# Cutting causal attention's diagonal chunks down to the columns that the mask leaves

## The diff under test

`qlo` is the first of the 512 query columns that a masked chunk `m = c - 8j` can reach: 128 times `m // 2`. Score and value matmuls of such a chunk work on the columns from `qlo` on only, and the mask multiplications on the 128 columns from `qlo` on; the mask tensor shrinks to one 128x128 block a chunk. The exponential is not changed: it still goes over all 1024 columns, those that hold older values too, which nothing reads.

```diff
-    masks_d = nc.dram_tensor("masks", [8, 128, 512], BF16, kind="ExternalInput").ap()
+    masks_d = nc.dram_tensor("masks", [8, 128, 128], BF16, kind="ExternalInput").ap()
...
             def emit_scores(pr, j, c, kg):
                 sl = kg % 2
+                qlo = 128 * ((c - 8 * j) // 2) if c >= 8 * j else 0
...
-                qA = qsb[0:64, 512 * j:512 * (j + 1)]
-                qB = qsb[64:128, 512 * j:512 * (j + 1)]
-                t.matmul(s_ps[0:64, cA:cA + 512],
+                qA = qsb[0:64, 512 * j + qlo:512 * (j + 1)]
+                qB = qsb[64:128, 512 * j + qlo:512 * (j + 1)]
+                t.matmul(s_ps[0:64, cA + qlo:cA + 512],
                          ksb[pr % 2][0:64, 128 * c:128 * c + 64], qA,
                          start=True, stop=True, tile_position=(0, 0))
...
+                qlo = 128 * ((c - 8 * j) // 2) if masked else 0
-                t.matmul(oAp[0:65, :],
+                t.matmul(oAp[0:65, qlo:512],
                          vtb[pr % 2][:, 130 * c:130 * c + 65],
-                         psb[sl][:, 0:512],
+                         psb[sl][:, qlo:512],
                          start=(c == 0), stop=(c == nch - 1))
...
                             m = c - 8 * j
+                            su = 128 * (m // 2)
                             _w(v, aE, kglob + 1)
-                            v.tensor_mul(psb[sl][:, 0:512], psb[sl][:, 0:512],
-                                         masks[:, 512 * m:512 * (m + 1)])
-                            _inc(v.tensor_mul(psb[sl][:, 512:1024], psb[sl][:, 512:1024],
-                                              masks[:, 512 * m:512 * (m + 1)]), vM, 1)
+                            v.tensor_mul(psb[sl][:, su:su + 128], psb[sl][:, su:su + 128],
+                                         masks[:, 128 * m:128 * (m + 1)])
+                            _inc(v.tensor_mul(psb[sl][:, 512 + su:512 + su + 128],
+                                              psb[sl][:, 512 + su:512 + su + 128],
+                                              masks[:, 128 * m:128 * (m + 1)]), vM, 1)
```

More of the change, by code:

```diff
@@ L103, in build_nc @@
     ident = nc.alloc_sbuf_tensor("ident_sb", [128, 128], BF16)
-    masks = nc.alloc_sbuf_tensor("masks_sb", [128, 8 * 512], BF16)
+    masks = nc.alloc_sbuf_tensor("masks_sb", [128, 8 * 128], BF16)
     czero = nc.alloc_sbuf_tensor("czero", [128, 1], F32)
@@ L179, in _ @@
                 for mi in range(8):
-                    sync.dma_start(masks[:, 512 * mi:512 * (mi + 1)], masks_d[mi]).then_inc(sA.sem, 16); sA.n += 16
+                    sync.dma_start(masks[:, 128 * mi:128 * (mi + 1)], masks_d[mi]).then_inc(sA.sem, 16); sA.n += 16
             @blk.vector
@@ L654, in emit_scores @@
                 cB = 1024 * sl + 512
-                qA = qsb[0:64, 512 * j:512 * (j + 1)]
-                qB = qsb[64:128, 512 * j:512 * (j + 1)]
-                t.matmul(s_ps[0:64, cA:cA + 512],
+                qA = qsb[0:64, 512 * j + qlo:512 * (j + 1)]
+                qB = qsb[64:128, 512 * j + qlo:512 * (j + 1)]
+                t.matmul(s_ps[0:64, cA + qlo:cA + 512],
                          ksb[pr % 2][0:64, 128 * c:128 * c + 64], qA,
                          start=True, stop=True, tile_position=(0, 0))
-                t.matmul(s_ps[64:128, cB:cB + 512],
+                t.matmul(s_ps[64:128, cB + qlo:cB + 512],
                          ksb[pr % 2][64:128, 128 * c + 64:128 * c + 128], qB,
                          start=True, stop=True, tile_position=(64, 64))
-                t.matmul(s_ps[64:128, cA:cA + 512],
+                t.matmul(s_ps[64:128, cA + qlo:cA + 512],
                          ksb[pr % 2][0:64, 128 * c + 64:128 * c + 128], qA,
                          start=True, stop=True, tile_position=(0, 64))
-                _inc(t.matmul(s_ps[0:64, cB:cB + 512],
+                _inc(t.matmul(s_ps[0:64, cB + qlo:cB + 512],
                               ksb[pr % 2][64:128, 128 * c:128 * c + 64], qB,
@@ L680, in emit_pv @@
                     _w(t, vCat, jg)
-                t.matmul(oAp[0:65, :],
+                qlo = 128 * ((c - 8 * j) // 2) if masked else 0
+                t.matmul(oAp[0:65, qlo:512],
                          vtb[pr % 2][:, 130 * c:130 * c + 65],
-                         psb[sl][:, 0:512],
+                         psb[sl][:, qlo:512],
                          start=(c == 0), stop=(c == nch - 1))
-                _inc(t.matmul(oBp[0:65, :],
+                _inc(t.matmul(oBp[0:65, qlo:512],
                               vtb[pr % 2][:, 130 * c + 65:130 * c + 130],
-                              psb[sl][:, 512:1024],
+                              psb[sl][:, 512 + qlo:1024],
                               start=(c == 0), stop=(c == nch - 1)), tP, 1)
@@ L1259, in _make_masks @@
     kk = np.arange(128)[:, None]
-    out = np.zeros((8, 128, 512), np.float32)
+    f = np.arange(128)[None, :]
+    tril = (kk <= f).astype(np.float32)
+    out = np.zeros((8, 128, 128), np.float32)
     for m in range(8):
-        for s in range(4):
-            f = np.arange(128)[None, :]
-            out[m][:, 128 * s:128 * (s + 1)] = (128 * m + kk <= 256 * s + 128 * p + f)
+        if m % 2 == 0:
+            out[m] = tril if p == 0 else 1.0
+        else:
+            out[m] = 0.0 if p == 0 else tril
     return out.astype(BFNP)
```

## The computation

```python
scores = jnp.einsum('bhqd,bhkd->bhqk', Qh, Kh) / jnp.sqrt(jnp.float32(dk))
scores = jnp.where(causal, scores, jnp.float32(-1e+30))
attn = jax.nn.softmax(scores, axis=-1)
out = jnp.einsum('bhqk,bhkd->bhqd', attn, Vh)
```

## The kernel as it stood

| what | before |
|---|---|
| time, median of 2 runs | 4761.75 us (4753.94 to 4769.56) |
| the profiled execution's own time | 4717.12 us |
| its span on the slowest core (8 cores: 4684.4 to 4715.5) | 4715.5 us |
| PE busy (TensorE matmul) | 2595.9 us (55%) |
| ACT busy (ScalarE), of it the exponentials L745 (960) | 1550.6 us (33%), 1150.5 us |
| DVE busy (VectorE), of it one half of the mask multiplications L842 (384) | 1437.8 us (30%), 163.1 us |
| mean granted TensorE clock of that core | 0.766 |

### Its profile

The page is one execution under the profiler, slowest core; times in us unless marked ns, Lnnn a source line. Parts: engine busy times, 40 slices in busy tenths (PEclk is TensorE's granted clock), DMA queues, the critical chain, the costliest instruction groups (busy, mean ns, idle before and its releaser), DMA issues. The chain is left out here.

```text
span 4715.5 us, 36133 instructions; the slowest of 8 cores (4684.4 to 4715.5 us)
## 1 busy us (share of the span) xinstructions
PE 2595.9 (55%) x11652; PEld 890.3 (19%) x11652; DVE 1437.8 (30%) x2249; ACT 1550.6 (33%) x1340; POOL 199.7 (4%) x340
## 2 busy tenths in 40 slices
PE   2027003675767676767676758676765215600379
PEld 0003001221212121222121212122221002200133
DVE  3311320233333333323333333333333152145123
ACT  1423420243434444444443434344445200044000
POOL 2101110000000000000000000000000010000000
PEclk9998557787878787878787878787877657755688
DMA  4785775001010101010101010000000455422754
GB/s 100 196 185 172 213 184 124 19 3 29 3 29 3 28 3 29 3 29 3 29 3 29 3 29 3 16 16 12 16 6 5 113 192 178 143 95 96 156 148 129
DMA packets 285256, 327.20 MB, mean 69 GB/s; under 512 B 230291, under 2 KB 233363, under 8 KB 270739
## 3 DMA queue, kind: packets, MB, share of 16 engines
q1 hardware_dynamic: 241430, 185.68, 15.5%
q0 software_dynamic: 43648, 139.21, 9.6%
HBM read 203.99 MB, written 100.66 MB: 65 GB/s over the span
## 5 line engine op out<-in xcount | busy, mean ns | idle before, releaser
L745 ACT ACTIVATE psb<-s_ps,cshift,cone 128x1024 bf16<-128x1024 f32 x960 | 1150.5, 1205 | 996.5 <-PE s_ps L666 988.4
L589 PE MATMUL kvp<-lnxT,kwsb 128*128 128x512 bf16 x1536 | 436.2, 416 | 530.2 <-DMA vwsb<-d_veff 482.0
L681 PE MATMUL oA<-psb,vtb 128*65 128x512 bf16 x960 | 416.7, 434 | 187.4 <-DVE psb L844 150.3
L605 PE MATMUL kvp<-lnxT,vwsb 128*128 128x512 bf16 x1536 | 426.6, 408 | 12.1 <-DVE vfm L775 6.9
L657 PE MATMUL s_ps<-qsb,ksb 64*64 64x512 bf16 x960 | 429.0, 447 | 5.2 <-ACT bc_sb L752 4.6
L663 PE MATMUL s_ps<-qsb,ksb 64*64 64x512 bf16 x960 | 429.3, 447 | 0.0
L660 PE MATMUL s_ps<-qsb,ksb 64*64 64x512 bf16 x960 | 428.9, 447 | 0.0
L666 PE MATMUL s_ps<-qsb,ksb 64*64 64x512 bf16 x960 | 428.9, 447 | 0.0
L1203 PE MATMUL fps<-wqT,xnT 128*128 128x512 bf16 x1024 | 237.0, 398 | 337.4 <-DMA wqT<-d_wq 337.4
L685 PE MATMUL oB<-psb,vtb 128*65 128x512 bf16 x960 | 406.1, 423 | 0.0
L842 DVE TENSOR_TENSOR psb<-psb,masks_sb 128x512 bf16<-128x512 bf16 x384 | 163.1, 425 | 675.8 <-ACT psb L745 675.8
(11 more groups left out here) (149 smaller groups left out, 2617.4 us busy)
## 6 DMA issues: line engine op xcount, KB each, us to landing
xtF<-x_full SPq DMA_DIRECT2D x32, 1024.0 KB, 6.7
d_lnx<-lsF POOLq DMA_DIRECT2D x32, 512.0 KB, 6.8
wfa<-wffn SPq DMA_DIRECT2D x32, 512.0 KB, 4.8
wfq<-wffn POOLq DMA_DIRECT2D x16, 1024.0 KB, 6.4
xot<-x_own SPq DMA_DIRECT2D x16, 1024.0 KB, 6.8
d_x<-x1s POOLq DMA_DIRECT2D x16, 1024.0 KB, 8.8
x1t<-d_x SPq DMA_DIRECT2D x16, 1024.0 KB, 4.9
x1h<-d_x SPq DMA_DIRECT2D x32, 512.0 KB, 4.6
```

What stands on the lines that cost most here:

```text
L589: last = t.matmul(kvp[:], kwsb[:, 128 * fc:128 * (fc + 1)], lnxT[:, T * fc + 512 * gq:T * fc + 512 * (gq + 1)], start=(fc == 0), stop=(fc ...
L605: last = t.matmul(kvp[:], vwsb[:, 128 * fc:128 * (fc + 1)], lnxT[:, T * fc + 512 * gq:T * fc + 512 * (gq + 1)], start=(fc == 0), stop=(fc ...
L681: t.matmul(oAp[0:65, :], vtb[pr % 2][:, 130 * c:130 * c + 65], psb[sl][:, 0:512], start=(c == 0), stop=(c == nch - 1))
L745: _inc(a.activation(psb[sl][:], s_ps[:, 1024 * sl:1024 * (sl + 1)], AF.Exp, bias=cshift[:], scale=cone[:]), aE, 1)
```

## A guess before measuring

A loop of latencies, not one full engine, was taken to pace masked chunks; 0.51, 0.10 and 0.16 us make 0.77 per two chunks, 0.385 each, 148 us over 384: from 4761.75 to 4614 us, between 4540 and 4695.

## On the chip

Run time went down by 3.0%.

The changed kernel took 0.9704 of the time before (95% interval 0.9651 to 0.9757), 3% faster. The medians of all runs are 4651.58 us after (11 runs) and 4734.37 us before (10 runs). The times of the changed kernel are then 4559.05 to 4611.75 us; 4611.75 us is the profiled execution, whose span is 4610.2 us.

The account below looks back on a forecast made before the run.

Parts of the forecast that it names:

- The total: Whole kernel: 384 masked chunks times 0.385 us, 148 us off 4761.75 us, to 4614 us; faster by over 2% with 0.77.
- The mask link: Masked chunks, first mask multiplication to value matmul: 0.91 us falls to 0.40 with 128 columns, 0.51 off per two chunks.
- The matmul links: Masked chunks: 0.58 us before the exponential and 1.38 us after the value matmul starts lose 0.10 and 0.16 us.
- Nothing else should take over: Masked chunks: the loop falls from 2.09 to about 1.70 us a chunk, still above the exponential's 1.21 us.
- All masked chunks counted alike: Attention stage: each of 384 masked chunks saves 0.385 us, all on the path; reciprocals between query blocks stay.
- The clock: TensorE in masked chunks: clock falling to 0.53 costs some 0.7 us a chunk, 4880 us at worst; slower by over 2%: 0.03.
- The forecast's own price: TensorE's lower clock in half of the masked chunks: the kernel would end near 4760 us.

## Afterwards

### Why the prediction was right

The main cause of the gain is the shorter mask. Masked chunks were paced by a loop of latencies (scores, exponential, mask, value matmul, then the scores two chunks on), and the mask is the link that the change shortened most. With the masks alone cut to 128 columns attention fell from 2813.6 to 2721.6 us, 92.0 us less; with the score and value matmuls alone cut to the columns that the mask leaves, by 52.5 us; with both by 132.8 us. The single gains add up to 11.7 us more than both together, so the mask brought some 80 to 92 us of it and the matmuls 41 to 53; each figure is one execution, in which chunks that no edit touches differ by up to 10.1 us. The forecast had put 0.51 us per two chunks on the mask and 0.26 on the matmuls, which is 98 and 50 us over 384 chunks: both shares were close.

**The total.** Forecast was 148 us off 4761.75, 3.1%, to 4614 us. The measured ratio of 0.9704 makes 141 us of 4761.75 (116 to 166 us by its interval); the attention stage alone lost 132.8 us. The forecast in us starts from two executions of the kernel before that were longer than the six beside the experiments (4698.01 to 4725.73 us), so the share is the fairer comparison. That the sum came out is partly luck: two errors below, a gain put too high beside projections and one put too low in two other places, nearly cancelled.

**The mask link: 0.51 us estimated, 0.41 measured.** From the first multiplication to the value matmul 0.91 us passed before and 0.50 after. A multiplication on a quarter of the columns kept 225 of its 425 ns: the two rows give (425 - 225) / 384 = 0.52 ns a column and a fixed part of about 158 ns. The Trainium skill, page "VectorE: DVE Perf Modes", section "The TRN2 errata — SBUF-src ops pay a fixed extra latency per instruction", gives a fixed term of about 150 cycles, measured on a bf16 copy; at the 0.96 GHz that it names this makes an estimate of 156 ns, and this case's trace agrees. The matmul links, put at 0.10 and 0.16 us, gave 0.05 and 0.10 in a chunk whose value matmul keeps 384 of 512 columns.

**"Nothing else should take over": wrong in part.** The forecast was that a masked chunk falls from 2.09 to about 1.70 us, 0.385 us each, and that only the exponential's 1.21 us could stop it. Beside projection matmuls it fell by 0.23 us only (187 intervals, 398.3 to 356.3 us). In query block 1, the second of a pair's four, the seven intervals between the starts of the eight masked exponentials were 1.75, 2.42, 1.97, 2.21, 1.97, 2.27 and 2.12 us and became 1.77, 1.97, 1.98, 1.61, 2.00, 1.50 and 2.32 (mean of the first ten pairs and 8 cores). The second, fourth and sixth lost 0.45, 0.60 and 0.77 us: the loop gives its gain once in two chunks. The first and third did not move, and with the masks taken out altogether they are 1.75 and 1.97 us still, where the fifth falls to 1.56. Unmasked chunks, which have no mask to wait for, took 1.81 us each (mean over 14 of them in the third query block, first ten pairs, kernel before), which points to TensorE's own order of work with all or most of its columns as the floor there. The seventh rose by 0.20 us, with the matmuls alone cut too but not with the masks alone: the projection matmuls come earlier and wait for VectorE's copy of the projection before, which stands behind a mask (0.22 us in the timeline). With the masks taken out altogether the seven came to 11.90 / 7 = 1.70 us each, the figure that had been forecast for the kernel with masks, where they are 13.15 / 7 = 1.88.

**All masked chunks counted alike: wrong, and it made up for the former.** In two places the mask is passed once per chunk and not once per two. At the end of a query block the reciprocals wait for the last value matmul, and 47 such intervals lost 0.81 us each. Beside transposes VectorE's copies queue behind the mask, and 33 such intervals lost 0.72 us each. With the masks alone cut they lost 0.48 and 0.49 us, about the whole mask link, where a masked chunk beside projections lost 0.15 us; the matmuls alone took off 0.44 and 0.30 us. Together these 80 intervals gave 61.9 us, where 0.385 us each would have given 30.8.

**The clock: named as the way to the other side, and it came in part.** The forecast held a lower clock less likely, since the projection matmuls would keep TensorE busy. Beside projections that came true: in the second query block of the first 11 pairs the granted clock was 1.00 before and 0.99 after. But 105 masked intervals have no projection left beside them; in most of them, those in the last query block of the first 11 pairs, the clock fell from 0.98 to 0.81 in the mean. Those 105 intervals show the price: the masks alone took 19.4 us off them, the matmuls alone 0.8 us, both 21.4 us. The forecast's own price for half of the masked chunks at the lower clock was added up wrongly: 4762 + 192 x 0.7 - 384 x 0.385 makes 4749 us, not 4760.

### What to carry to other kernels

Before a saving is counted chunk by chunk, ask how often each place passes the shortened link: once per iteration, once per two with double buffers, or once per block. Ask also what the same loop costs where the link is missing altogether, for that is a floor (here the unmasked chunks, 1.81 us). In a loop of latencies try the small operation between two engines before the matmuls: here the masks alone gave 92.0 us, the matmuls alone 52.5. An in-order engine that serves two loops, here VectorE with masks and copies, makes one loop wait for the other's inputs.

### What the hardware showed that was not expected

Fewer columns can make the same matmuls slower in a stretch where TensorE waits anyway. In the third query block of the last pair the kernel before and the kernel with the matmuls alone cut, which differ in the matmuls' columns only, issued the same 42 matmuls in a window; with 512 columns they were busy 6.52 us in 11.10 us at a granted clock of 1.00, with fewer columns 7.39 us in 12.00 us at 0.64. The clock in this query block is the same on all 8 cores, 1.00 in the first kernel and 0.64 in the second. With the masks alone cut it was 1.00, the engine busy 6.52 us in 9.90 us. With fewer columns and short masks it was 0.95 in a window of 9.60 us, and over the cores between 0.64 and 1.00.
